# One shared sorted buffer for the first expert layer, and routing cut into smaller pieces, in a two-layer graph and expert network

**Profile.** The page is one execution under the profiler, slowest core; times in us unless marked ns, Lnnn a source line. Parts: engine busy times, 40 slices in busy tenths (PEclk is TensorE's granted clock), DMA queues, the critical chain, the costliest instruction groups (busy, mean ns, idle before and its releaser), DMA issues.

```text
span 1198.8 us, 18355 instructions
## 1 busy us (share of the span) xinstructions
PE 1055.3 (88%) x5740; PEld 760.1 (63%) x5741; DVE 587.2 (49%) x1703; ACT 543.3 (45%) x984; POOL 471.1 (39%) x779
## 2 busy tenths in 40 slices
PE   3878978599998989999898799996788999998990
PEld 2645433367776744564585346546778999998990
DVE  5854694211136435554765555434556434443544
ACT  3655774344442467665545566644323233232220
POOL 5121237154450630000131056631452777775751
PEclk9678999799999999999999899997999999998995
DMA  9940001143342200000000021105354777879767
GB/s 283 368 183 0 1 5 53 40 116 110 91 110 66 59 22 10 0 1 1 0 1 1 1 81 43 45 23 162 106 171 142 232 261 241 277 251 316 273 188 238
DMA packets 110149, 137.12 MB, mean 114 GB/s; under 512 B 12482, under 2 KB 79858, under 8 KB 110066
## 3 DMA queue, kind: packets, MB, share of 16 engines
q1 hardware_dynamic: 97266, 109.57, 28.5%
q0 software_dynamic: 12800, 26.50, 6.7%
HBM read 89.33 MB, written 46.69 MB: 113 GB/s over the span
## 4 chain that ended last, share of the span: by engine, by line
PE 72%; DVE 13%; POOL 5%; ACT 4%; issue 3%; DMA 3%; SPq 0%; DVEq 0%; POOLq 0%; ACTq 0%
PE bank L1239 15%; PE bank L1213 14%; PE bank L1220 9%; PE bank L1249 8%; PE bank L984 5%; PE bank L1100 5%; PE bank L1133 3%; POOL sorted_in L617 3%; PE bank L1161 2%; PE bank L942 1%; PE bank L1229 1%; PE bank L1150 1%; PE bank L953 1%; PE bank L1122 1%; PE bank L1142 1%
## 5 line engine op out<-in xcount | busy, mean ns | idle before, releaser
L1213 PE MATMUL bank<-sb_R,sb_wih_sb 128*128 128x512 f32 (+2 forms) x504 | 201.3, 550 | 6.9 <-ACT sb_R L869 5.7
L869 ACT ACTIVATE sb_R<-bank,sb_lb_sb 128x512 f32<-128x512 f32 (+2 forms) x252 | 152.4, 634 | 78.0 <-PE bank L1220 68.5
L640 POOL DMA_INDIRECT expert_out<-sb_R,sb_slot_row x144 | 140.6, 976 | 80.4 <-issue 30.9
L892 ACT ACTIVATE sb_R<-bank 114x384 f32<-114x384 f32 x144 | 70.7, 491 | 218.1 <-PE bank L1239 218.1
L1779 DVE TENSOR_TENSOR sb_R<-sb_R,bank 114x384 f32<-114x384 f32 x144 | 79.7, 554 | 174.9 <-PE bank L1249 171.4
L1213 PEld LDWEIGHTS bank<-sb_R,sb_wih_sb 128*128 128x128 f32 x504 | 96.2, 192 | 104.8 <-issue 74.9
L576 POOL TENSOR_TENSOR sb_ln_p<-sb_ST 128x8 f32<-128x8 f32 (+2 forms) x17 | 3.8, 222 | 307.6 <-DVE sb_ST L1442 196.3
L1249 PE MATMUL bank<-sb_BIG,sb_R 114*128 x864 | 121.9, 278 | 1.7 <-DVE sb_R L1738 1.7
L1239 PE MATMUL bank<-sb_xt,sb_BIG 128*114 128x128 f32 x864 | 110.0, 279 | 7.4 <-issue 3.8
L1220 PE MATMUL bank<-sb_R,sb_whh_sb 128*128 128x512 f32 (+2 forms) x288 | 111.2, 529 | 1.0 <-DVE sb_R L1720 1.0
L1249 PEld LDWEIGHTS bank<-sb_BIG,sb_R 114*128 114x128 f32 x864 | 109.2, 193 | 2.0 <-issue 1.8
(11 more groups left out here) (233 smaller groups left out, 1651.0 us busy)
## 6 DMA issues: line engine op xcount, KB each, us to landing
sb_BIG<-up_t SPq DMA_DIRECT2D x72, 342.0 KB, 6.1
sb_wih_sb<-up_t SPq DMA_DIRECT2D x36, 342.0 KB
sb_whh_sb<-up_t SPq DMA_DIRECT2D x36, 342.0 KB
sb_XS<-expert_in SPq DMA_DIRECT2D x18, 528.0 KB
expert_in<-sb_R SPq DMA_DIRECT2D x18, 512.0 KB, 5.9
sb_R<-expert_out SPq DMA_DIRECT2D x8, 1024.0 KB, 9.4
sorted_in<-sb_R SPq DMA_DIRECT2D x10, 512.0 KB, 5.9
sb_XS<-sorted_in SPq DMA_DIRECT2D x20, 256.0 KB, 3.4
```

The lines of the kernel that those rows point to most:

```text
L640: pool.indirect_dma_start(out=expert_out, out_offset=bass.IndirectOffsetOnAxis(ap=slot_row[:, i:i + 1], axis=0), in_=yd[i // 8 % RING][:, ...
L869: act.activation(gb[s][k][:, 0:c], bank[4 * s + k][:, 0:c], funcs[k], bias=lb_sb[:, (p - 1) * GATES + k:(p - 1) * GATES + k + 1]).then_inc ...
L892: act.activation(sl[j % 2][0:HC, :], bank[2 + 2 * (j % 2)][0:HC, 0:KU * P], ACT.Silu).then_inc(d2_silu, 1)
L1213: mm = pe.matmul(bank[4 * s + k][:, 0:c].rearrange("p (w b) -> p w b", b=GH), wih_sb[:, p - 1, k * P:(k + 1) * P], xin, start=True, stop=( ...
```

**Timings so far.**

| what | before |
|---|---|
| median of 3 runs | 1200.18 us (1198.41 to 1200.46) |
| the profiled execution: its time, its span | 1200.54 us, 1198.8 us |
| PE, DVE, ACT, POOL busy | 88%, 49%, 45%, 39% |
| the chain that ended last, by engine | PE 72%, DVE 13%, POOL 5%, ACT 4%, issue 3%, DMA 3% |
| first and last scatter into the sorted buffers (L617) | 175.8 us and 292.0 us |
| PE busy in the stretch from 250 to 365 us (first expert stage) | 115.0 us of 115.0 us |
| mean granted TensorE clock | 0.944 of full speed |

**Reference program.**

```python
x = x + gated_graph(layernorm(x))     # adjacency 256 x 256, three sigmoid gates
# first expert layer: shared hidden layer, one expert of 8 for each token
H = gelu(layernorm(x) @ W1 + b1)      # 128 -> 512
probs = softmax(H @ Wg + bg); e = argmax(probs)
x = x + probs[e] * (H @ Wd[e] + bd[e])
# graph layers and recurrence over windows of 1, 2, 3, 4 nodes
h = relu(adj @ (layernorm(x) @ Wg0 + bg0)); h = relu(adj @ (h @ Wg1 + bg1))
for p in 1, 2, 3, 4:
    h[last node of each window of p] = lstm_p(window)
x = x + h
# second expert layer: two experts of 8 for each token, gates renormalised
y_e = (silu(z @ w1[e].T) * (z @ w3[e].T)) @ w2[e].T      # z = layernorm(x), 128 -> 341 -> 128
x = x + sum over the two chosen e of gate_e * y_e
```

**Modification.** The first expert layer's two sorted buffers become one of 72 slots. The first half's experts fill slots from the front; a slot that an expert leaves partly filled stays open for that expert's rows of the second half, which then get new slots behind. Blocks 0 to 5 hold slots that the first half has closed; from block 6 on the load waits for the second half's scatter. `SharedPlaces` works out the places and the table of experts. The second half's rank matmul, its copies and its exponentials come before the first block. A semaphore of its own (`dest`) tells GpSimd that places are ready, ahead of the table of experts. The second router's arithmetic is cut into more and smaller pieces, spread over recurrent steps 0 to 13 (0 to 8 before), and its scatter begins at step 13 (10 before). In the last stage the first load of expert rows is issued ahead of four of the weight loads, one transpose group of the recurrent result is moved to its start, the results' layout in DRAM gives each partition a contiguous stretch, and the last 8 tiles are loaded, added and stored in two blocks of 4. VectorE normalises the second half's rows for the second router in the last stage, as before. The core of the diff:

```diff
...
 
     HALVES = 2
     NH = NTILE // HALVES
-    NSLOT0 = -(-(NH + E - 1) // 4) * 4
+    NSLOT0 = -(-(NTILE + E - 1) // 4) * 4
+    CLOSED0 = (NH - E + 1) // 4 * 4
+    OPEN0 = NH + E - 1
     NSLOT1 = -(-(2 * NH + E - 1) // 8) * 8
 
...
         nsd, nsg = sem("d1_norm_step"), sem("g_norm_step")
         b2_out = [sem("b2_out0"), sem("b2_out1")]
-        NB2 = HALVES * NSLOT0 // 4
+        NB2 = NSLOT0 // 4
+        B2A, B2B = CLOSED0 // 4, -(-OPEN0 // 4)
         xs = [view(XS, u * 8 * D, 8, D) for u in range(2)]
         yb = [view(R3, u * BANK, 4, D) for u in range(2)]
         b3_x, b3_t = sem("b3_x"), sem("b3_t")
...
...
                         lstm_steps.append((p, t, s, edges[i + s], edges[i + s + 1] - edges[i + s]))
         NL = len(lstm_steps)
         assert all(cw * GH <= BANK for p, t, s, w0, cw in lstm_steps)
-        SCATTER_STEP = 10
+        SCATTER_STEP = 13
 
         def nodes_of(half, p, t, w0, cw):
             first = w0 * p + t
...
...
 
 
             def b2_store(g, k, u):
-                half = b2_half[1]
                 sp.wait_ge(b2_yo, g + 1)
-                sp.dma_start(rows_of(sorted_out[half], g - half * B2H, 4), yb[u]).then_inc(b2_out[u], 16)
+                sp.dma_start(rows_of(sorted_out, g, 4), yb[u]).then_inc(b2_out[u], 16)
 
             def b2_load(g, u):
-                half = b2_half[0]
                 if not known_below(g, 2):
                     sp.wait_ge(b2_tr, g - 1)
-                sp.dma_start(xs[u][:, 0:4, :], rows_of(sorted_in[half], g - half * B2H, 4)).then_inc(b2_in[u], 16)
-
-            b2_half = [0, 0]
+                sp.dma_start(xs[u][:, 0:4, :], rows_of(sorted_in, g, 4)).then_inc(b2_in[u], 16)
 
             def b2_both(g, k, u):
                 b2_load(g, u)
...
             sp.wait_ge(a_t1, NA)
             b2_load(0, 0)
             b2_load(1, 1)
-            for half in range(HALVES):
-                first = half * B2H
-                if half > 0:
-
-                    sp.wait_ge(s_scat[0][half], 16 * NH)
-                    b2_half[0] = half
-                    for g in range(first, first + 2):
-                        b2_both(g, g // 2, g % 2)
-                b2_half[1] = half
-                run_pairs(sp, first + 2, first + B2H, b2_both)
+            run_pairs(sp, 2, B2A, b2_both)
+            sp.wait_ge(s_scat[0][1], 16 * NH)
+            run_pairs(sp, B2A, NB2, b2_both)
             for g in range(NB2 - 2, NB2):
                 b2_store(g, g // 2, g % 2)
 
...
...
-            def d2_weights(g):
+            def d2_weights(g, first=0, end=8):
                 tile_list = tile_e[:, :, :].rearrange("a h s -> a (h s)")
                 _, er = nc.values_load_multi_w_load_instructions(
-                    tile_list[0:1, 8 * g:8 * g + 8], engines=[SP_ENGINE], min_val=0, max_val=E - 1,
+                    tile_list[0:1, 8 * g + first:8 * g + end], engines=[SP_ENGINE], min_val=0, max_val=E - 1,
                     skip_runtime_bounds_check_because="clamped to the last expert where it is computed")
-                for j in range(8):
+                for j in range(first, end):
                     if g > 0:
                         sp.wait_ge(d2_h, 8 * g - 7 + j)
                     elif j == 4:
                         sp.wait_ge(l_g, HALVES * gates_before[NL])
-                    sp.dma_start(wst[j], up_t[bass.ds(er[j], 1), :, :].rearrange("a p n -> p (a n)")).then_inc(d2_up_in[j], 16)
+                    sp.dma_start(wst[j], up_t[bass.ds(er[j - first], 1), :, :].rearrange("a p n -> p (a n)")).then_inc(d2_up_in[j], 16)
+
+            home = expert_out[PADS:PADS + 2 * TOK, :].rearrange("(p t k) d -> p t k d", p=P, k=2)
 
             def d3_load(half):
                 sp.wait_ge(s_scat[1][HALVES - 1], 32 * NH)
...
                     sp.wait_ge(d3_x, 2 * NF)
-                for i in range(NF):
-                    t0 = half * NH + 8 * i
-                    sp.dma_start(both[i], expert_out[PADS + 2 * P * t0:PADS + 2 * P * (t0 + 8), :].rearrange(
-                        "(t p k) d -> p t k d", p=P, k=2)).then_inc(y_in[half * NF + i], 16)
+                for i in D3_OF[half]:
+                    t0, n = D3_BLOCKS[i]
+                    sp.dma_start(both[i], home[:, t0:t0 + n, :, :]).then_inc(y_in[i], 16)
 
             def d3_store(half):
-                for i in range(NF):
-                    g = half * NF + i
-                    sp.wait_ge(d3_x, 2 * g + 2)
-                    sp.dma_start(out.rearrange("(t p) d -> p t d", p=P)[:, 8 * g:8 * g + 8, :],
-                                 X[:, 8 * g:8 * g + 8, :]).then_inc(out_sem, 16)
+                for i in D3_OF[half]:
+                    t0, n = D3_BLOCKS[i]
+                    sp.wait_ge(d3_x, 2 * i + 2)
+                    sp.dma_start(out.rearrange("(t p) d -> p t d", p=P)[:, t0:t0 + n, :],
+                                 X[:, t0:t0 + n, :]).then_inc(out_sem, 16)
 
             sp.wait_ge(rd.tiles, 1)
-            d2_weights(0)
+            d2_weights(0, 0, 4)
...
...
                 ln_finish(8 * g, 8 * g + 8, False, a_rstd)
 
             def scatter(layer, half, r, K):
-                pool.wait_ge(r.tiles, half + 1)
+                pool.wait_ge(r.dest, half + 1)
                 if half == 0:
                     pool.wait_ge(zeroed, ZEROS)
-                rows, src = (sorted_in, XN[:, half * NH:(half + 1) * NH, :]) if layer == 0 else (expert_in, XR)
+                rows, src = (sorted_in, XN[:, half * NH:(half + 1) * NH, :]) if layer == 0 else (expert_in[half], XR)
                 for t in range(half * NH, (half + 1) * NH):
                     if (layer, half) == (0, 1):
-                        pool.wait_ge(b2_h, KH * 2 + 7 * (t - NH) // 8)
+                        pool.wait_ge(b2_h, 1 + 5 * (t - NH) // 8)
                     elif (layer, half) == (1, 0):
                         pool.wait_ge(l_h, NL + SCATTER_STEP + (NL - 1 - SCATTER_STEP) * t // NH)
                     for k in range(K):
                         pool.indirect_dma_start(
-                            out=rows[half], out_offset=bass.IndirectOffsetOnAxis(ap=dest_i[:, k, t:t + 1], axis=0),
+                            out=rows, out_offset=bass.IndirectOffsetOnAxis(ap=dest_i[:, k, t:t + 1], axis=0),
                             in_=src[:, t - half * NH, :], in_offset=None).then_inc(s_scat[layer][half], 16)
 
             def gather(half):
-                done = (half + 1) * B2H
+                done = (B2B, NB2)[half]
                 pool.wait_ge(b2_out[0], 16 * (done - done // 2))
                 pool.wait_ge(b2_out[1], 16 * (done // 2))
                 pool.wait_ge(s_scat[0][half], 16 * NH)
                 for t in range(half * NH, (half + 1) * NH):
                     i = t - half * NH
                     if half == 0:
-                        pool.wait_ge(b2_h, KH * (B2H + 1) + 7 * i // 8)
+                        pool.wait_ge(b2_h, KH * (B2B + 1) + 5 * i // 8)
                     elif i < 3 * NGH:
                         pool.wait_ge(c1_h, i // 3 + 1)
                     else:
                         pool.wait_ge(l_h, i - 3 * NGH + 1)
                     pool.indirect_dma_start(
-                        out=XN[:, t, :], out_offset=None, in_=sorted_out[half],
+                        out=XN[:, t, :], out_offset=None, in_=sorted_out[0:4 * done * P, :],
                         in_offset=bass.IndirectOffsetOnAxis(ap=dest_i[:, 0, t:t + 1], axis=0)).then_inc(s_gath[t // 8], 16)
 
             def rows_home(i):
...
...
                 if p == NA // HALVES:
                     route_exp(0, rb, 0)
             b1_part_copy(NG - 1)
+            route_copies(0, rb, 1)
+            route_exp(0, rb, 1)
             copy_xt(r2, 0, 0)
 
...
...
                                        bias=lb_sb[:, (p - 1) * GATES + k:(p - 1) * GATES + k + 1]).then_inc(l_act, 1)
                     act.wait_ge(l_c, steps0 + n + 1)
                     act.activation(tcs[s][:, 0:c], cst[s][:, 0:c], ACT.Tanh).then_inc(l_tc, 1)
-                    if half > 0 and n == 4:
+                    if half > 0 and n == 7:
+                        route_exp(1, rd, 0)
+                    if half > 0 and n == 8:
                         route_copies(1, rd, 0)
-                        route_exp(1, rd, 0)
                 act.wait_ge(l_h, (half + 1) * NL)
...
...
             b1_partial(NG - 1)
             b1_logits(NG - 1)
             pe.wait_ge(rb.xt, NG)
+            rank(0, rb, 1)
             pe.wait_ge(a_mul, NA)
             pe.wait_ge(rb.st, NG)
             pe.wait_ge(w_in, W_ALL)
...
             def b2_pe(g, k, u, first, last):
                 hidden(r2, g, u)
                 if first:
-                    rank(0, rb, HALVES - 1)
                     pe.wait_ge(rb.ranks_sb, HALVES)
-                    pe.wait_ge(rb.tiles, 1)
+                    pe.wait_ge(rb.tiles, HALVES)
                 if not last:
```

(191 more changed lines are left out.)

101 lines of the change are left out of this document (53 added, 48 removed).

**Estimate beforehand.** The prediction took TensorE to limit the first expert stage and, mostly, the last, with routing on VectorE delaying the recurrence; 14.9 + 4 + 12 + 6 + 4 + 1 = 42 us gained gave 1158 us, range 1147 to 1171.

**Outcome.** The edit saved 2.8% of the run time.

The changed kernel takes 1167.14 us (median of 4 runs, 1165.54 to 1167.5), beside 1200.32 us before (median of 4, 1198.41 to 1201.18). The ratio is 0.9723 with a 95% interval of 0.9706 to 0.974: 33.2 us faster. The profiled execution has a span of 1163.8 us, 35.0 us less than before; its own time was 1165.54 us, 1.6 us under the median.

The account below looks back on a forecast made before the run.

Parts of the forecast that it names:

- Two blocks less, 14.9 us: First expert stage, TensorE-limited at 7.45 us a block: 72 slots instead of 80 leave 18 of 20 blocks, gaining 14.9 us.
- Routing ahead of the first products, 4 us: Before first expert products: scatter 1 us sooner, rank matmul ahead of the load, put at 3 us; third block's wait, 1 us.
- The scatter should finish near 260 us, just ahead of that block's need: First expert stage: the second half's scatter, last issued at 292 us before, should end near 260 us, before block six.
- the strongest rival: Block six: scatter stays late, TensorE idles some 30 us; about 1211 us if other terms fail. Held unlikely; 0.03 for slower.
- Routing in the recurrence, 12 us: Second half's recurrent stage: 17.3 us lost to routing lumps on VectorE; cut and spread it should lose about 5, gaining 12.
- Entry of the last stage, 6 us: Last stage's entry: expert-row load issued first, not behind four weight loads, takes about half as long and begins earlier; 6 us.
- Last stage, 1 us: Inside the last stage: smoother routing gives perhaps 1 us.
- that stage is otherwise limited by TensorE and unchanged: Last stage: apart from the perhaps 1 us of smoother routing, TensorE limits it and nothing changes.
- Tail, 4 us: Kernel's end: last load waits 11.8 us on the DMA; contiguous reads of a partition and smaller last blocks give 4 us.

**Why the prediction was right, and where it was not.**

The forecast was 1158 us in a range of 1147 to 1171; measured were 1167.1. The main cause of the gain is that TensorE, which sets the pace, has two blocks less to compute (15 us) and waits less for the routing and for loads; a new wait for the scatter takes a part of it back. By the two traces the gains add up: 12.3 us up to the first recurrence (two blocks and the earlier routing, less the new wait), 9.3 us in the second half's recurrence, 5.4 us at the entry of the last stage and 6.8 us inside it, with 1.2 us at the end. With two empty blocks put back the kernel took 1182.1 us, 15.0 us more. With the shared buffer and the routing ahead of it alone, everything else as before, it took 1188.4 us, so these bring 11.8 of the 33.2 us, with the new wait already taken off.

- **Two blocks less, 14.9 us: right.** A block took 7.45 us in both traces, and with twenty blocks the kernel took 15.0 us more.
- **Routing ahead of the first products, 4 us: right in sum.** The first products start 3.3 us sooner (227.96 us), and the third block's wait of about 1 us is gone. The earlier scatter gave less than the 1 us put on it: it starts 2.3 us sooner, but its second row group took 3.08 us to issue and its last went out 0.4 us sooner.
- **"The scatter should finish near 260 us, just ahead of that block's need": wrong, and the largest miss.** The sixth block of the shared buffer (counted from zero) needs the second half's rows, and TensorE has its transposes ahead of the products of block five. The last scatter went out at 264.28 us and its rows were loaded at 269.6 us. TensorE stood idle for 4.8 us and then ran its products at a clock of 0.72, 6.8 us lost in all. The idea that the prediction called the strongest rival happened, at a quarter of its feared 30 us. Two things were left out. First, landing and load take another 5.3 us behind the last scatter, so that even "near 260" was no more than just in time: TensorE wanted the rows at 264.9 us. Second, 32 scatters need 39.2 us from the first one (39.9 us in the trace of before, 175.84 to 215.70 us), so that the start counts in full. The places were ready at 221.8 us, and a wait in the changed program (the hold) kept the first scatter back until TensorE's first hidden matmul, 3.3 us more. With the hold taken out the kernel took 1160.6 us, 6.5 us less, and TensorE's wait fell from 5.2 to 0.3 us; the traces place 4.8 of the 6.5 us there. That kernel began its products 1.6 us later; with the start of the changed kernel some 2 us of the wait would be left (an estimate: 0.3 and 1.6 us).
- **Routing in the recurrence, 12 us: right in kind, too large.** The loss fell from 17.6 to 8.3 us, not to 5. With the router's arithmetic in lumps again, this stretch took 10.2 us more (58.28 against 48.06 us); the whole kernel took only 5.5 us more. In its trace that stretch began 1.4 us sooner and the last stage ran 2.3 us shorter, most of it since TensorE's clock did not fall after a wait there. Of what is left a part is not VectorE's: at 658.6 us ScalarE loads the table for the exponentials and then the recurrence's table again, 1.28 us each, on the chain, while TensorE waits from 658.6 to 665.0 us. No run leaves these loads out, so what they cost is not shown.
- **Entry of the last stage, 6 us: right (5.4).** The load of expert rows was to be issued ahead of the weights. With the old order of loads alone the kernel took 1170.95 us; the load then takes 6.86 us and stands on the chain, and the entry is 4.2 us longer.
- **Last stage, 1 us: too small, it gave 6.8.** The steps that failed are the 1 us put on smoother routing there and "that stage is otherwise limited by TensorE and unchanged". Up to the wait at the first result loads, the part in which the second half is routed, it took 268.1 us against 271.8, 3.6 us less. With everything but the shared buffer as before it took 272.0, and with only the recurrence's routing put back in lumps 267.9, so this gain comes from what was changed behind the recurrence; it is there too with the old order of loads (268.3) and with the old layout (268.1). No run tells the smaller routing pieces there from the moved transpose group. The other 3.2 us come behind that point. The contiguous layout gives about 0.8 of them (TensorE waits 3.86 us with the old layout, 2.78 with the new), and about 1.1 us came at the end, where an add of VectorE no longer stands before the last tile's output.
- **Tail, 4 us: too large, it gave 1.2.** Loads became faster (430 against about 350 GB/s), but VectorE's adds and then the stores at 347 GB/s set the end. With the old layout alone the kernel took 1170.0 us, 2.9 us more, of which 1.2 in the tail; that tail of 23.3 us is as long as the one before the change, so by this comparison the smaller last blocks gave nothing.

Counted by the spans of the two traces, 35.0 us came of the 42 forecast: 6.6 us too much was expected of the first expert stage, 2.7 of the routing in the recurrence, 0.6 of the entry and 2.8 of the tail, and 5.8 too little of the last stage. The medians differ by 33.2 us, 1.8 us less than the spans, mostly because the changed kernel's profiled run was 1.6 us under its median; this last part of the miss is not placed by the traces.

**What to carry to other kernels.**

When one pass is split so that a later part must arrive before a fixed block, count the whole way in the slowest engine's own rate: ready time, number of transfers times the time of one, landing, load; a pacing wait ahead of the first transfer adds in full. Look also at which work stands behind the waiting step in TensorE's program: here block five's products waited for block six's rows. A wait of a few microseconds can cost more than its length, since the work behind it may run at the lower clock. Faster loads at a kernel's end help only until the next limit, here the adds and the stores. And a profiled run can lie off its kernel's median by as much as a small term: here by 1.6 us.

**What the runs showed of the hardware.**

- Where nothing held it back, GpSimd issued an indirect DMA of 128 rows every 1.26 to 1.27 us (0.96 busy, 0.30 between) in the kernel before, the changed one and the one without the hold. The first two of a program took longer: the second 3.08 us in the changed kernel, 3.09 without the hold and 1.25 before.
- A wait can cost more than its length, and its length alone does not tell whether it will. At one place of the last stage TensorE waited 2.78 us in the changed kernel and 2.45 us in the one without the hold, and the granted clock over the next 2.7 us was 0.61 in both. With the recurrence's routing in lumps it waited 2.42 us there and with the old order of loads 2.57 us, and the clock stayed at 1.00. After 4.8 us in the first expert stage it was 0.72 over 6.1 us in the changed kernel; all five variants that kept the hold show 0.72 there too. That the clock has two levels, 1.2 and 2.4 GHz, and is at the lower one after TensorE was idle is stated by the Trainium skill in "TensorE: Matmul & The Clock Gate" (section "What's actually happening"); the falls agree with it.
- Loads into on-chip memory reached 430 GB/s for contiguous stretches of 8 KB for each partition and 357 GB/s for pieces of 1 KB. The Trainium skill's "DMA: Bandwidth & Descriptors" (section "Measured (HBM→SBUF, 128 partitions, SWDGE, issued from GpSimd)") lists 425 GB/s for its 16 MB transfer; the 430 GB/s are close to it.
- The two table loads of ScalarE around the router's exponentials took 1.28 us each, and the operation behind each began 0.02 us after it. The Trainium skill's "ScalarE: Activation LUTs" (section "What ACT_TABLE_LOAD costs") gives 1283 ns for the load, which agrees, and 1380 ns of drain besides, about 2.66 us in all for a switch. Here a switch took 1.3 us, from the end of the operation before it (658.61 us) to the start of the next (659.92 us), and the measurement decides.
